# Gates of a delta-rule attention kernel evaluated as Silu on ScalarE, and the output scaling moved to VectorE

## The diff under test

ScalarE evaluates Silu itself, in one pass, for k and q together, for z, and for v. The three VectorE operations that made the gate from tanh are gone, and so are the factors of two and four that went with them. Silu and the exponential of dec are in different function tables, so ScalarE loads a table twice in each slot: ahead of the Silu of kq and ahead of dec. The copy of ys now stands ahead of the gate of z in ScalarE's list. The scaling of os by rstd is one VectorE operation behind mp; it was four ScalarE operations behind dec.

```diff
@@ ScalarE
-                nc.scalar.activation(kq[:, r1], ckq[:], ACT.Tanh, scale=0.5).then_inc(a_thkq, 1)
+                nc.scalar.activation(kq[:, r1], ckq[:], ACT.Silu).then_inc(a_kq, 1)
+                if do3:
+                    copy(ys[:], bank(11, U, P), p_y, a_y, m3, -1.0)
                 if do3:
                     act.wait_ge(d_og, m3 + 1)
                 act.wait_ge(p_z, m1 + 1)
-                nc.scalar.activation(zs[:, r1], bank(12, U, P), ACT.Tanh, scale=0.5).then_inc(a_thz, 1)
-                if do3:
-                    copy(ys[:], bank(11, U, P), p_y, a_y, m3, -1.0)
+                nc.scalar.activation(zs[:, r1], bank(12, U, P), ACT.Silu).then_inc(a_z, 1)
                 act.wait_ge(d_cv0, m1 + 1)
                 act.wait_ge(d_cv1, m1 + 1)
-                nc.scalar.activation(vch[:], cv[:], ACT.Tanh, scale=0.5).then_inc(a_thv, 1)
+                wait(act, p_vt, m1)
+                nc.scalar.activation(vch[:], cv[:], ACT.Silu).then_inc(a_v, 1)
...
                     nc.scalar.activation(dec[:, u], gm[:, u], ACT.Exp, bias=si[:, r1, 0, u:u + 1]).then_inc(a_dec, 1)
-                if do3:
-                    act.wait_ge(g_rstd, m3 + 1)
-                    for u in range(U):
-                        last = nc.scalar.activation(os_[:, u], os_[:, u], ACT.Copy, scale=rstd[:, u:u + 1])
-                    last.then_inc(a_on, 1)
@@ VectorE
-                silu2(zs[:, r1], bank(12, U, P), a_thz, d_z)
-                silu2(flat(kq[:, r1]), flat(ckq[:]), a_thkq, d_kq)
-                wait(dve, p_vt, m1)
-                silu2(flat(vch[:]), flat(cv[:]), a_thv, d_v)
...
                         mp[:, r1, u], bank(20, 4, P)[:, 2 * (u // NV):2 * (u // NV) + 2], bp[:, u:u + 1],
                         bc(dec[:, u], 1, 2), ALU.mult, ALU.mult).then_inc(d_mp, 1)
+                if do3:
+                    dve.wait_ge(g_rstd, m3 + 1)
+                    nc.vector.tensor_tensor(os_[:], os_[:], bc(rstd[:], 2, P), ALU.mult).then_inc(d_on, 1)
@@ TensorE (the waits for kq, z and v likewise turn from VectorE's to ScalarE's)
                     pe.wait_ge(d_mp, 4 * m1)
-                    pe.wait_ge(a_on, m3 + 1)
+                    pe.wait_ge(d_on, m3 + 1)
                 project(4 if do3 else 6, 1, p_q)
```

More of the change, by code:

```diff
@@ L142, in build @@
             "k q v0 v1 z ks qs n sq x w xo y py up qkt vt kk ot wo").split())
[L144 to L149, removed]
+        a_tap, a_z, a_kq, a_v, a_n, a_x1, a_xt, a_xl, a_w, a_xo, a_o1, a_y, a_ss, a_sso, a_dec, a_vt = (
+            sem("act_" + n) for n in "tap z kq v n x1 xt xl w xo o1 y ss sso dec vt".split())
+        (d_cvk, d_cvq, d_cv0, d_cv1, d_dl, d_vn, d_o, d_s, d_tq, d_rec, d_bp,
+         d_wk, d_kd, d_mp, d_var, d_og, d_acc, d_eq, d_si, d_on) = (sem("dve_" + n) for n in (
+            "cvk cvq cv0 cv1 dl vn o s tq rec bp wk kd mp var og acc eq si on").split())
         d_tap = [sem(f"dve_tap_{n}") for n in ("k", "q", "v0", "v1")]
@@ L489, in body @@
                 pe.wait_ge(d_cv0, m1 + 1)
-                pe.wait_ge(d_kq, m1 + 1)
+                pe.wait_ge(a_kq, m1 + 1)
                 for n in range(2 * NB):
@@ L503, in body @@
                     out_project(m3)
-                pe.wait_ge(d_z, m1 + 1)
+                pe.wait_ge(a_z, m1 + 1)
                 for b in range(NB):
@@ L515, in body @@
                              (lambda u, h: nn[h, 1, u], lambda u, h: nn[h, 0, u]))
-                pe.wait_ge(d_v, m1 + 1)
+                pe.wait_ge(a_v, m1 + 1)
                 if not steady:
@@ L524, in to_channels @@
             def to_channels(m):
-                pe.wait_ge(a_on, m + 1)
+                pe.wait_ge(d_on, m + 1)
                 for u in range(U):
@@ L580, in _ @@
             act.wait_ge(in_c, 16 * 4)
-            nc.scalar.activation(os_[:], bc(cst[:, C_ZERO:C_ZERO + P], 1, U), ACT.Copy).then_inc(a_on, 1)
             nc.scalar.activation(nega, rows[:, NVH:2 * NVH], ACT.Exp).then_inc(pre_a, 1)
@@ L601, in body, with tap0 @@
                 taps = wh[:, WCOLS:WSLOT]
-                def tap0(n, dst, g, s, before):
+                def tap0(n, dst, g, s):
                     act.wait_ge(s, m1 + 1)
-                    wait(act, before, m1)
                     nc.scalar.activation(dst, bank(g, NB, WIN)[:, :, 0:P], ACT.Copy,
@@ L624, in body @@
                         act.dma_start(wo[:], wout[loop[0]]).then_inc(in_wo, 16)
-                tap0(0, ckq[:, :, 0, :], 2, p_k, d_kq)
-                tap0(1, ckq[:, :, 1, :], 4 if do3 else 6, p_q, d_kq)
+                tap0(0, ckq[:, :, 0, :], 2, p_k)
+                tap0(1, ckq[:, :, 1, :], 4 if do3 else 6, p_q)
                 if do3:
@@ L638, in body @@
                     copy(wx[low], by_unit(part(6, low, 0, 1)), p_w, a_w, m3, -1.0)
-                tap0(2, cv[:, :, 0, :], 9, p_v0, d_v)
-                tap0(3, cv[:, :, 1, :], 10, p_v1, d_v)
+                tap0(2, cv[:, :, 0, :], 9, p_v0)
+                tap0(3, cv[:, :, 1, :], 10, p_v1)
                 if do3:
@@ L714, in _ @@
             nc.vector.memset(uf[:], 0.0)
+            nc.vector.memset(os_[:], 0.0).then_inc(d_on, 1)
             nc.vector.memset(half[:], 0.5)
@@ L801, in conv @@
                             ALU.mult, ALU.add).then_inc(d_tap[n] if i < TAPS - 1 else done, 1)
[L803 to L808, removed]
                 if not steady and t == -AHEAD:
@@ L837, in body @@
                         only(dve, loop[1] < 1, value_alone)
+                    dve.wait_ge(a_z, m1)
                     gate(m3, (r + RING - 1) % RING)
@@ L840, in body @@
                 if do3:
-                    nc.vector.scalar_tensor_tensor(by_batch(eq[:]), bc(tq[:, r3, NB:2 * NB], 2, NV), 4 * RMS_EPS * 4 * P,
+                    nc.vector.scalar_tensor_tensor(by_batch(eq[:]), bc(tq[:, r3, NB:2 * NB], 2, NV), RMS_EPS * P,
                                                    by_batch(si[:, r3, 6, :]), ALU.mult, ALU.mult).then_inc(d_eq, 1)
                 conv((2, 3), (3, 2), (3, 3))
-                silu2(zs[:, r1], bank(12, U, P), a_thz, d_z)
-                silu2(flat(kq[:, r1]), flat(ckq[:]), a_thkq, d_kq)
-                wait(dve, p_vt, m1)
-                silu2(flat(vch[:]), flat(cv[:]), a_thv, d_v)
                 if do3:
@@ L870, in body @@
                 dve.wait_ge(a_ss, 4 * (m1 + 1))
-                nc.vector.scalar_tensor_tensor(tq[:, r1], ss[:], 0.25, eps[:], ALU.mult, ALU.add).then_inc(d_tq, 1)
+                nc.vector.scalar_tensor_tensor(tq[:, r1], ss[:], 1.0, eps[:], ALU.mult, ALU.add).then_inc(d_tq, 1)
                 dve.wait_ge(d_tq, m1 + 1)
@@ L875, in body @@
                 dve.wait_ge(d_si, m1 + 1)
-                nc.vector.scalar_tensor_tensor(by_batch(bp[:]), bc(rec[:, 0:NB], 2, NV), 0.25, by_batch(si[:, r1, 1, :]),
+                nc.vector.scalar_tensor_tensor(by_batch(bp[:]), bc(rec[:, 0:NB], 2, NV), 1.0, by_batch(si[:, r1, 1, :]),
                                                ALU.mult, ALU.mult).then_inc(d_bp, 1)
@@ L880, in body @@
                     dve.wait_ge(a_sso, 4 * (m3 + 1))
-                    nc.vector.scalar_tensor_tensor(var[:], sso[:], 4.0 / P, eq[:], ALU.mult, ALU.add).then_inc(d_var, 1)
+                    nc.vector.scalar_tensor_tensor(var[:], sso[:], 1.0 / P, eq[:], ALU.mult, ALU.add).then_inc(d_var, 1)
                 dve.wait_ge(d_bp, m1 + 1)
@@ L942, in normalise @@
                     last.then_inc(f_y, 1)
+            dve.wait_ge(a_z, ITEMS)
             gate(ITEMS, RING - 1)
@@ L991, in body @@
                 wait(pool, a_dec, 4 * m1)
-                wait(pool, a_on, m3 + 1)
+                wait(pool, d_on, m3 + 1)
                 nc.gpsimd.tensor_tensor(gm[:], gr[:, (r + 1) % 2].rearrange("p (u i) -> p u i", u=U), bc(never, 1, U),
```

## The program it belongs to

```python
mixed = silu(causal_depthwise_conv(x @ Wqkv.T, conv_w))   # q, k, v
z = x @ Wz.T
q = l2norm(q) / sqrt(128); k = l2norm(k)
# per step: state = state*exp(g); delta = (v - state@k)*beta
#           state = state + k*delta; core = state@q
core_n = core * rsqrt(mean(core*core) + EPS) * norm_w * silu(z)
x = layernorm(x + core_n @ Wout.T)
x = layernorm(x + x @ (weight*scale).T + bias)
```

## The kernel as it stood

| | before |
|---|---|
| median of 3 runs | 2399.23 us (2399.05 to 2401.52) |
| profiled execution, its span | 2400.91 us, 2399.1 us |
| TensorE (PE) busy | 2310.5 us, 96% |
| VectorE (DVE) busy | 2057.0 us, 86% |
| ScalarE (ACT) busy | 1792.2 us, 75% |
| GpSimd (POOL) busy | 1697.1 us, 71% |
| TensorE's share of the chain that ended last | 82% |
| mean granted TensorE clock | 0.993 |

### Its profile

How to read it: one execution, slowest core, us unless ns; L and a number is a source line. 1 busy time by engine, 2 the same in 40 slices (tenths; PEclk the granted TensorE clock), 3 DMA queues, 4 the chain that set the end, 5 groups by cost and what they waited for, 6 DMA issues and landing times.

```text
span 2399.1 us, 79610 instructions
## 1 busy us (share of the span) xinstructions
PE 2310.5 (96%) x23662; PEld 1921.4 (80%) x23662; DVE 2057.0 (86%) x5358; ACT 1792.2 (75%) x6170; POOL 1697.1 (71%) x4565
## 2 busy tenths in 40 slices
PE   5899999999999999999999999999999999999996
PEld 4687888878888787888878888888888888888885
DVE  5688888888888888888888888888888888888888
ACT  3577777777777777777777777777777777777772
POOL 1677777777777777777777777777777777777774
PEclk9899999999999999999999999999999999999998
DMA  3221221222112222122222222221212222222121
GB/s 142 46 58 38 45 56 42 59 42 54 43 42 57 44 54 47 39 53 48 52 48 51 43 45 50 50 51 45 56 37 48 53 45 56 42 54 43 41 59 38
DMA packets 406908, 120.91 MB, mean 50 GB/s; under 512 B 307096, under 2 KB 384744, under 8 KB 406632
## 3 DMA queue, kind: packets, MB, share of 16 engines
q1 hardware_dynamic: 402280, 103.76, 19.5%
q10 hardware_dynamic: 4608, 16.91, 2.2%
HBM read 71.35 MB, written 44.90 MB: 48 GB/s over the span
## 4 chain that ended last, share of the span: by engine, by line
PE 82%; ACT 5%; DMA 3%; DVE 3%; SPq 3%; issue 3%; POOL 1%; DVEq 0%; POOLq 0%; ACTq 0%
PE bank L372 17%; PE bank L366 15%; PE bank L378 9%; PE bank L464 9%; PE bank L536 8%; PE bank L507 4%; ACT ys L612 3%; PE bank L391 3%; PE bank L437 3%; PE bank L454 3%; PE bank L521 3%; PE bank L425 3%; PE bank L492 2%; SPq L298 2%; PE bank L528 2%
## 5 line engine op out<-in xcount | busy, mean ns | idle before, releaser
L1025 POOL TENSOR_TENSOR tl<-tl,prod 32x14 f32<-32x14 f32 (+6 forms) x1820 | 524.5, 288 | 142.6
L1021 POOL TENSOR_TENSOR prod<-lanes,tl 32x14 f32<-32x14 f32 (+6 forms) x1820 | 503.8, 277 | 132.5
L372 PE MATMUL bank<-xw,wh 128*128 (+1 forms) x2096 | 521.9, 391 | 18.6 <-issue 10.2
L372 PEld LDWEIGHTS bank<-xw,wh 128*128 128x128 f32 x2096 | 385.7, 190 | 89.7 <-issue 20.0
L799 DVE SCALAR_TENSOR_TENSOR cv<-bank,wh,cv 128x256 f32<-128x256 f32 x786 | 355.9, 480 | 96.6 <-ACT cv L607 90.0
L799 DVE SCALAR_TENSOR_TENSOR ckq<-bank,wh,ckq 128x256 f32<-128x256 f32 x786 | 344.1, 479 | 20.9 <-ACT ckq L607 5.2
L1008 POOL TENSOR_TENSOR tl<-lanes,cst 32x256 f32<-32x256 f32 x130 | 109.2, 840 | 273.5 <-DMA lanes<-m_rows 273.5
L607 ACT ACTIVATE ckq<-bank,wh 128x256 f32<-128x256 f32 x262 | 124.3, 474 | 236.3 <-PE bank L372 236.3
L464 PE MATMUL bank<-xw,wh 128*128 (+1 forms) x1048 | 260.9, 390 | 0.0
L536 PE MATMUL bank<-wo,og 128*128 128x256 f32 x1032 | 245.8, 381 | 7.9 <-DVE os L852 7.0
L378 PE MATMUL bank<-state,kq 128*128 128x256 f32 x896 | 243.4, 394 | 0.0
(11 more groups left out here) (137 smaller groups left out, 5493.9 us busy)
## 6 DMA issues: line engine op xcount, KB each, us to landing
gr<-g_rows SPq DMA_DIRECT2D x132, 256.0 KB, 3.2
m_rows<-mp SPq DMA_DIRECT2D x130, 256.0 KB
mp<-cst SPq DMA_DIRECT2D x1040, 4.0 KB, 1.8
tu<-from_lanes SPq DMA_DIRECT2D x1032, 8.0 KB, 1.7
wh<-wall ACTq DMA_DIRECT2D x16, 776.0 KB, 4.4
from_lanes<-tl SPq DMA_DIRECT2D x258, 32.0 KB
lanes<-m_rows SPq DMA_DIRECT2D x130, 32.0 KB, 1.9
wo<-wout ACTq DMA_DIRECT2D x16, 256.0 KB, 2.7
```

Of the source, the lines that this page charges most:

```text
L372: last = nc.tensor.matmul(bank(g, NB, WIN), w[:, n, k, :], xw[:, cx, k, :, :], start=k == 0, stop=k == KT - 1)
L1021: nc.gpsimd.tensor_tensor(part, bc(lanes[:, j, j + 1:], 2, j), bc(tl[:, 0, j, 0:j], 1, n), ALU.mult).then_inc(g_step, 1)
L1025: nc.gpsimd.tensor_tensor(tl[:, 0, j + 1:, 0:j], tl[:, 0, j + 1:, 0:j], part, ALU.subtract).then_inc(g_step, 1)
```

## Forecast, written ahead of the run

TensorE was taken to bound the kernel before, at about 17.6 us a slot. Loads and scaling delay each slot's q projection and vn products: about 2.3 us times 128 slots is 290 us, giving 2690 us, between 2590 and 2760 us.

## Timing with the edit

Run time went up by 10.3%.

The changed kernel takes 2647.07 us (median of 4 runs, 2644.96 to 2648.98) where the kernel before, timed beside it, takes 2399.40 us: 10.3% slower, ratio 1.103 (95% interval 1.1012 to 1.1047). Over 128 slots the 247.7 us are 1.94 us a slot.

What follows compares the result with a forecast made beforehand.

Steps and rivals of the forecast that it cites:

- TensorE bounds the kernel, and the q projection has 0.45 us to spare.: At the slot's end: TensorE, busy in 96% of the span, is the bound; q starts 0.45 us after mp ends.
- The loads stand where ScalarE has no gap, at 1.28 us each.: On ScalarE, two table loads a slot, ahead of kq and dec, take 1.28 us each, with no gap at either place.
- The first load makes the squares 1.0 us late.: On ScalarE, the load ahead of kq, partly absorbed by the old wait for TensorE, starts squares about 1.0 us later.
- The second load brings dec to 2.3 us late.: On ScalarE, both loads together make dec 2.3 us late: it ends at 1220.7 and not at 1218.4.
- The scaling behind mp adds its own time to the ring from one slot's q projection to the next.: On VectorE, scaling os takes 0.69 us behind mp; q starts 2.1 us late, a delay that recurs from slot to slot.
- 2.4 us for the products of vn: On TensorE behind the q projection: the products of vn start 2.4 us late, as vn needs another 1.2 us on VectorE.
- VectorE's relief is worth no more than small waits.: If loads fall into gaps, less VectorE work saves TensorE only small waits for kq and os: some 2385 us; faster 0.04.

## Review

### Why the prediction was right, and where a term was too large

The forecast was slower, at 2690 us within 2590 to 2760 us; the time is 2647.07 us. The main cause of the loss is the two table loads a slot, and of those the one ahead of dec: with Tanh in place of Silu, which needs no load in the loop, and all else as changed, the kernel took 2475.74 us, 171.3 us less; with the first load alone moved to where ScalarE waits, it took 2625.09 us, 22.0 us less, so that 149.4 us are left for the load ahead of dec. With os scaled on ScalarE in both kernels, the two loads cost 160.6 us. The second cause is the scaling of os behind mp: with no loads, putting it back on ScalarE as well gave 2408.19 us, another 67.6 us less. The 8.0 us that are left of the 246.8 us, against the kernel before at 2400.24 us in the same comparison, were not explained. The new order of ys and the gate of z was never put back, so its own share in the loss is not known.

- "TensorE bounds the kernel, and the q projection has 0.45 us to spare." Right in kind. In the profile before, the k, q and v projections waited 3.2 us for other engines (2.6 us for uf, 0.6 us for mp); in the changed kernel they idled for 189.4 us, 177.1 us of them for the scaled os. The 0.45 us were read in a slot that ends a head, in which TensorE has no product for the new state; in the median slot of that trace q starts 0.61 us after mp ends.
- "The loads stand where ScalarE has no gap, at 1.28 us each." Right: 131 loads at each place, of 1283 ns. The second starts 0.01 us after the accumulator read ahead of it ends (1217.72 to 1217.73), and dec 0.02 us after the load. The Trainium skill, on its page "ScalarE activation tables: per-element evaluation and per-set limits", section "What a function is on this engine", has two functions of different sets one load of 1283 ns apart, and an instruction cost that doesn't depend on the table; the trace agrees with both (kq took 631 ns with Tanh and 630 ns with Silu). The Trainium skill's page "ScalarE: Activation LUTs", section "What ACT_TABLE_LOAD costs", adds a drain of about 1380 ns to each switch, 2.66 us in all. This trace shows no such time: the step from the load to the Silu behind it is 1.29 us, and that decides here.
- "The first load makes the squares 1.0 us late." Mis-sized: this is the step that failed. From the place of kq to the first square took 4.07 us before (1210.87 to 1214.94) and 4.50 us after (1210.92 to 1215.42), so 0.43 us. The forecast laid the gates and copies end to end by their durations of 0.6 us; and that sum puts the end of v's gate at 1214.6, which is 0.8 us and not 1.0 us behind the one before (1213.77). In the trace they overlap, and each starts 0.47 to 0.54 us after the one ahead (1212.21, 1212.75, 1213.22, 1213.70, 1214.22). And before, ScalarE had waited in that stretch for TensorE, 0.32 us ahead of the gate of z and 0.23 us ahead of ys, which the load fills. Even the 0.43 us are not the load's alone. With Tanh for Silu and all else as changed, no load stands there, and the stretch still takes 4.46 us (1208.57 to 1213.03): ys, now ahead of the gate of z, waits 1.15 us for TensorE, and that gate runs behind ys and no longer in the wait. The forecast had no term for this order. So in the new order the load mainly fills a wait, and moving it gave back 0.17 us a slot; what it would cost in the old order was not run. The Trainium skill states the overlap of successive activations as about 93 ns on the page "ScalarE: Activation LUTs", section "What ACT_TABLE_LOAD costs"; here ys, 0.58 us long, is followed after 0.47 us, an overlap of 0.11 us. The rows are from the timelines of ScalarE, three of the kernel before and four of the one with Tanh for Silu:

```profile
1211.82 0.60 ACT L657 ACTIVATE zs<-bank 128x512 f32<-128x512 f32 x1 [0.32 <-PE bank L464]
...
1213.15 0.62 ACT L662 ACTIVATE vch<-cv 128x512 f32<-128x512 f32 x1
...
1214.94 0.28 ACT L678 ACTIVATE junk<-bank 128x128 f32<-128x128 f32 x1
...
1208.57 0.63 ACT L651 ACTIVATE kq<-ckq 128x512 f32<-128x512 f32 x1
1210.35 0.60 ACT L610 ACTIVATE ys<-bank 128x512 f32<-128x512 f32 x1 [1.15 <-PE bank L366]
...
1213.03 0.28 ACT L677 ACTIVATE junk<-bank 128x128 f32<-128x128 f32 x1
...
1215.21 1.28 ACT L689 ACTIVATE dec<-gm,si 128x128 f32<-128x128 f32 x4
```

- "The second load brings dec to 2.3 us late." Also too large in sum: from the place of kq to dec took 6.25 us before (1210.87 to 1217.12) and 8.11 us after (1210.92 to 1219.03), 1.86 us more. Against the kernel with Tanh for Silu, where the stretch takes 6.64 us (1208.57 to 1215.21), the loads add only 1.47 us; the other 0.39 us are there without any load, in the new order, and that they bring the sum nearer to the forecast is luck. The second load itself was slightly under-sized in the forecast. From the first square to dec took 2.18 us before and 3.61 us after, so 1.43 us rather than 1.28 us, as dec no longer overlaps the operation ahead of it. Together the two errors (0.57 us too much, 0.15 us too little) are 0.42 us a slot or 54 us over 128 slots, a little more than the 43 us by which the forecast was too high.
- "The scaling behind mp adds its own time to the ring from one slot's q projection to the next." Right: os starts 1.57 us after mp and vn 0.60 us after os. (The forecast's 2.4 us for the products of vn come out of its own figures as 2.3 us: 1224.2 less 1221.87, their start before.) Without the loads the move costs 67.6 us, 0.53 us a slot; with them 78.3 us, 0.61 us a slot.
- "VectorE's relief is worth no more than small waits." Right in that nothing came of it: in the kernel with neither loads nor the moved scaling, VectorE is busy for 1791.0 us and not 2057.0 us, and the time is 2408.19 us. The new order of ys is in that kernel too, and the relief alone was not run.

### What to carry to other kernels

A table load is paid where it stands in the list, not in a sum of busy times: in the order of this kernel the same 1283 ns cost 0.17 us a slot ahead of work that would have waited anyway, and, by difference, 1.17 us ahead of an exponential that the next slot hangs on. A new order of two operations can open or fill such a wait too, so it is worth a run of its own. Before taking a function out of a set that the loop already uses, count the loads that this brings and ask of each whether the engine would be idle there. And here work taken off VectorE, which did not set the time, gave back nothing that shows, while one operation of 0.68 us put last ahead of the q projection, for which TensorE waits, cost 0.53 to 0.61 us in each slot.

### What was not expected of the hardware

GpSimd's small operations became faster though none was changed: the updates of tl fell from a mean of 288 to 257 ns, and those of prod from 277 to 245 ns. The timelines of the kernel before, GpSimd and then VectorE, show what lengthened them.

```profile
1212.78 0.28 POOL L1025 TENSOR_TENSOR tl<-tl,prod 32x56 f32<-32x56 f32 x1
1213.15 0.73 POOL L1021 TENSOR_TENSOR prod<-lanes,tl 32x56 f32<-32x56 f32 x1
1213.95 0.76 POOL L1025 TENSOR_TENSOR tl<-tl,prod 32x56 f32<-32x56 f32 x1
1214.80 0.27 POOL L1021 TENSOR_TENSOR prod<-lanes,tl 32x54 f32<-32x54 f32 x1
...
1212.45 0.69 DVE L806 SCALAR_TENSOR_TENSOR zs<-zs,bank 128x512 f32<-128x512 f32 x1 [0.40 <-ACT zs L657]
1213.06 0.68 DVE L806 SCALAR_TENSOR_TENSOR kq<-kq,ckq 128x512 f32<-128x512 f32 x1
1213.87 0.69 DVE L806 SCALAR_TENSOR_TENSOR vch<-vch,cv 128x512 f32<-128x512 f32 x1
```

An operation of 0.27 us takes 0.73 us when it starts just after a VectorE product with both inputs in SBUF, and it ends 0.14 to 0.15 us after that product does. Beside the product for z, one of whose inputs is in PSUM (bank), tl takes 0.28 us. In the trace before, 260 of these 3640 operations take over 0.45 us; in the kernel after, the products are gone, none does, and the two lengthened here take 0.27 and 0.29 us. The Trainium skill, page "SBUF — State Buffer", section "SBUF: two separate sides", has VectorE operations with two SBUF inputs and GpSimd operations that read SBUF hold a shared pair of ports, each for its whole instruction, and the trace agrees. It bore on one experiment as well: with the loads out and the scaling left on VectorE, the scaling of os, both of whose inputs are in SBUF, met GpSimd's root nkr, and their means rose from 680 to 760 ns and from 686 to 1124 ns. The 0.08 us more for os lie ahead of the q projection; over 128 slots that is some 10 us, an estimate, of the 16 us by which that kernel lay above its expected range. No run separates them.

```profile
1218.63 1.14 POOL L974 TENSOR_TENSOR nkr<-tq,half 128x2 f32<-128x2 f32 x1
...
1218.47 0.75 DVE L885 TENSOR_TENSOR os<-os,rstd 128x512 f32<-128x512 f32 x1
```

These two lines are from the timelines of that kernel: GpSimd's root starts while VectorE scales os, and takes 1.14 us.
